# Layer 1 of a four-layer graph network: mixing with the adjacency before the weight product

## What was changed

Mixing comes first: the node rows of a pair are the stationary operand, in four chunks of 128 features, and the turned adjacency (high and low part side by side, 256 columns) moves. The result comes out turned (features on partitions), in two halves, which ScalarE and VectorE add and ScalarE and GpSimd split into high and low; it then goes into the weight product. The transposes of layer 1 are gone. `aggregate(k + 3)` is issued behind `product(k)`. The six setup groups stand one to a slot in slots 14 to 19, and V2's chunks in slots 20, 21, ahead of V3's in 22, 23. `splits` is as before.

```diff
-        nodes = [sb(f"nodes{i}", [P, 2, D], F32R) for i in range(3)]
+        nodes = [sb(f"nodes{i}", [P, 2, D], F32R) for i in range(4)]
...
-        M_SLOT, V3_SLOT, V2_SLOT = 16, 18, 20
-        setup_after = {M_SLOT - 2: (ROW_WEIGHTS,), M_SLOT - 1: (CONST2,),
-                       M_SLOT: (M0, M0 + 1), M_SLOT + 1: (M0 + 2, M0 + 3)}
-        ROW_WEIGHT_SLOTS = range(C + 2, 2 * C + 2)
+        SETUP_SLOT, V2_SLOT, V3_SLOT = 14, 20, 22
+        ROW_WEIGHT_SLOTS = range(C, 2 * C)
...
 # GpSimd
+            def feat_low(k):
+                pool.wait_ge(s["feat_hi"], k + 1)
+                q = slot_pair(k) % IN_FLIGHT
+                nc.gpsimd.tensor_tensor(featT[:, q, L], chunks(row_scratch[:, k % 2, :]), featT[:, q, H].bitcast(F32),
+                                        ALU.subtract).then_inc(s["feat_lo"], 1)
...
             for k in range(SLOTS):
...
+                if 2 <= k < SLOTS - 2:
+                    feat_low(k + 2)
                 for m, c in late_chunks(k):
                     low_chunk(m, c)
...
 # TensorE
-            def support(k, before_chunk=None):
...
-                rows_times(support_ps[k % 2], slot_pair(k), (w_gcn1, w_gcn2, w_gcn3)[slot_step(k)],
-                           before_chunk=before_chunk).then_inc(s["support_mm"], 1)
             def aggregate(k):
...
-                mix(feat_ps[q % IN_FLIGHT], adjT[:, q], nodes[k % 3]).then_inc(s["gcn_mm"], 1)
-            def turn_hidden(k):
-                pe.wait_ge(s["hidden"], hidden_count(k))
-                turn(feat_ps[slot_pair(k) % IN_FLIGHT], row_scratch[:, k % 2, :]).then_inc(s["turn_hidden_mm"], 1)
+                x, aT = slot_nodes(k), adjT[:, slot_pair(k)]
+                for c in range(C):
+                    dst, cols = agg_ps[k % 2][:, c], slice(c * P, (c + 1) * P)
+                    mm(dst, x[:, H, cols], aT, start=True, stop=False)
+                    last = mm(dst[:, 0, :], x[:, L, cols], aT[:, H, :], start=False, stop=True)
+                last.then_inc(s["agg_mm"], 1)
+            def product(k):
...
+                rows_times(product_ps[k % 2], slot_pair(k), (w_gcn1, w_gcn2, w_gcn3)[slot_step(k)]) \
+                    .then_inc(s["product_mm"], 1)
...
             for k in range(2, SLOTS):
-                support(k)
-                if slot_step(k - 2) < GCN_STEPS - 1:
-                    turn_hidden(k - 2)
-                elif turned_after(k) is not None:
-                    turn1(turned_after(k))
-                if k == SLOTS - 2:
-                    turn2(0)
-                    turn2(1)
-                aggregate(k - 1)
-                for group in setup_after.get(k, ()):
-                    setup(group)
+                product(k)
+                if k + AHEAD < SLOTS:
+                    aggregate(k + AHEAD)
+                if setup_at(k) is not None:
+                    setup(setup_at(k))
+                if k in (SLOTS - 3, SLOTS - 2):
+                    turn2(k - SLOTS + 3)
             query(0, 0)
-            aggregate(SLOTS - 1)
 # ScalarE
+            def agg_part(k):
+                wait(act, s["feat_lo"], k - 1)
+                act.wait_ge(s["agg_mm"], k + 1)
+                copy(chunks(row_scratch[:, k % 2, :]), agg_ps[k % 2][:, :, 1, :]).then_inc(s["agg_part"], 1)
+            def feat_high(k):
+                high(feat(slot_pair(k), H), chunks(row_scratch[:, k % 2, :]), s["agg_sum"], k + 1, s["feat_hi"])
 # VectorE
+            def agg_sum(k):
+                part = chunks(row_scratch[:, k % 2, :])
+                dve.wait_ge(s["agg_part"], k + 1)
+                ve.tensor_tensor(part, agg_ps[k % 2][:, :, 0, :], part, ALU.add).then_inc(s["agg_sum"], 1)
```

More of the change, by code:

```diff
@@ L141, in build @@
         bank = [bank01[:, 0:BANK], bank01[:, BANK:]]
-        bank += [ctx.enter_context(nc.psum_tensor(f"bank{i}", [P, BANK], F32))[:] for i in range(2, 8)]
+        bank += [ctx.enter_context(nc.psum_tensor(f"bank{i}", [P, BANK], F32))[:] for i in range(2, 6)]
+        bank67 = ctx.enter_context(nc.psum_tensor("bank67", [P, 2 * BANK], F32))
+        bank += [bank67[:, 0:BANK], bank67[:, BANK:]]
         LEAD = D // 2
@@ L151, in build @@
         aw_ps, bias_hop_ps, edge_const_ps = bank[6:8], bank[5], bank[4][:, 0:1]
-        support_ps, feat_ps, setup_ps = [bank[1], bank[7]], [bank[6], bank[0], bank[2], bank[4]], [bank[3], bank[5]]
+        agg_ps = [b[:].rearrange("p (c a n) -> p c a n", c=C, a=2) for b in (bank01, bank67)]
+        product_ps, setup_ps = [bank[2], bank[4]], [bank[3], bank[5]]
         q2_ps, scores_ps, mix_ps, value_ps = [bank[1], bank[7]], bank[5:7], [bank[0], bank[4]], [bank[2], bank[4]]
@@ L193, in build @@
             gcn_bias_loaded adjT_loaded adjT_hi adjT_lo
-            turn1_mm x1_bias feat_hi feat_lo support_mm node_hi node_lo gcn_mm hidden turn_hidden_mm
+            x1_bias feat_hi feat_lo product_mm node_hi node_lo agg_mm agg_part agg_sum hidden
             x2T_mm x2T_hi x2T_lo x2_bias q2T_mm q2T_hi q2T_lo value_mm value_hi value_lo row_sum2 rowbias2 scores_mm
@@ L238, in build, with setup_at @@
         SETUP_GROUPS = M0 + C
-        M_SLOT, V3_SLOT, V2_SLOT = 16, 18, 20
-        setup_after = {M_SLOT - 2: (ROW_WEIGHTS,), M_SLOT - 1: (CONST2,),
-                       M_SLOT: (M0, M0 + 1), M_SLOT + 1: (M0 + 2, M0 + 3)}
-        ROW_WEIGHT_SLOTS = range(C + 2, 2 * C + 2)
+        SETUP_SLOT, V2_SLOT, V3_SLOT = 14, 20, 22
+        ROW_WEIGHT_SLOTS = range(C, 2 * C)
         KEY_BIAS_SLOTS = range(GROUP_SLOTS + 1, GROUP_SLOTS + 3)
+        def setup_at(k):
+            return k - SETUP_SLOT if 0 <= k - SETUP_SLOT < SETUP_GROUPS else None
         def late_chunks(k):
@@ L264, in hidden_count, with first_slot, slot_nodes @@
             return k // GROUP_SLOTS * (GROUP_SLOTS - IN_FLIGHT) + k % GROUP_SLOTS + 1
-        def turned_after(k):
-            return slot_pair(k + 2) if k + 2 < SLOTS and slot_step(k + 2) == 0 else None
+        def first_slot(q):
+            return q // IN_FLIGHT * GROUP_SLOTS + q % IN_FLIGHT
+        def slot_nodes(k):
+            return nodes[(k + 3) % 4]
+        AHEAD = 3
         block = ctx.enter_context(nc.Block())
@@ L373, in _, with residual_bias @@
                 low_chunk(HOP0, c)
[L375 to L378, removed]
+            def feat_low(k):
[3 more added lines that the diff above has]
+                                        ALU.subtract).then_inc(s["feat_lo"], 1)
+            for p in range(PAIRS - 2):
+                for m, c in gcn_chunks(p):
+                    low_chunk(m, c)
+                if p + 3 == PAIRS:
+                    feat_low(0)
                 inv_std(0, p)
+            feat_low(1)
             pool.wait_ge(s["bias_loaded"], 16 * 2)
-            def residual_bias(p, used, bias, done):
-                pool.wait_ge(used, p + 1)
+            def residual_bias(p, used, count, bias, done):
+                pool.wait_ge(used, count)
                 nc.gpsimd.tensor_tensor(xs[:, p, :], xs[:, p, :], bias[:], ALU.add).then_inc(done, 1)
             for k in range(SLOTS):
+                if k == 1:
+                    feat_low(2)
+                if k == 2:
+                    feat_low(3)
+                if 2 <= k < SLOTS - 2:
+                    feat_low(k + 2)
                 for m, c in late_chunks(k):
@@ L394, in _ @@
                         .then_inc(s["qk3_lo"], 1)
-                if slot_step(k) == 0:
-                    residual_bias(slot_pair(k), s["turn1_mm"], bias_gcn3, s["x1_bias"])
+                if k in (3, 4):
+                    inv_std(0, PAIRS - 5 + k)
+                if slot_step(k) == 1:
+                    q = slot_pair(k)
+                    residual_bias(q, s["node_lo"], first_slot(q) + 1, bias_gcn3, s["x1_bias"])
                 if slot_step(k) == GCN_STEPS - 1:
@@ L399, in _ @@
             for p in range(PAIRS):
-                residual_bias(p, s["row_sum2"], bias_v2, s["x2_bias"])
+                residual_bias(p, s["row_sum2"], p + 1, bias_v2, s["x2_bias"])
                 if p >= 2:
@@ L511, in mix_hop0 @@
                 mix(hop0_ps[p % 2], blocksT[p % 2], nodes[2], start=False).then_inc(s["hop_mm"], 1)
[L513 to L520, removed]
             pe.wait_ge(s["pool_const"], 2)
@@ L547, in _ @@
                     turn_trans(p + 1)
-                if p + 3 == PAIRS:
-                    turn1(0)
                 mix_hop0(p)
@@ L554, in _ @@
                 edge_broadcast(p + 2)
-                if p + 3 == PAIRS:
-                    turn1(1)
-                hop0(p + 2)
-            def support(k, before_chunk=None):
[L561 to L568, removed]
-                rows_times(support_ps[k % 2], slot_pair(k), (w_gcn1, w_gcn2, w_gcn3)[slot_step(k)],
-                           before_chunk=before_chunk).then_inc(s["support_mm"], 1)
+                if p + 3 < PAIRS:
+                    hop0(p + 2)
             def aggregate(k):
@@ L574, in aggregate @@
                 pe.wait_ge(s["node_lo"], k + 1)
-                q = slot_pair(k)
```

(203 more changed lines are left out.)

2 lines of the change are left out of this document (removed).

## What the kernel has to compute

```python
# x (128, 64, 512), adj (128, 64, 64), float32; four layers, each x = layernorm(x + layer(x, adj))
def _gcn_layer(x, adj, W, b):                       # layer 1, three steps
    support = jnp.einsum('bnf,fh->bnh', x, W)
    return jnp.einsum('bnm,bmh->bnh', adj, support) + b
x = relu(_gcn_layer(batch_graph, adj, W1, b1))
x = relu(_gcn_layer(x, adj, W2, b2))
out = _gcn_layer(x, adj, W3, b3)
```

## The kernel as it stood

| what | value |
|---|---|
| median of three runs | 319.45 us |
| the profiled execution, its time | 317.53 us |
| its span, slowest core (1) | 315.7 us |
| PE busy | 303.0 us (96%) |
| DVE, ACT, POOL busy | 222.1, 125.6, 81.2 us |
| chain that ended last | PE 93%, DMA 2%, DVE 2% |

### One profiled run, no edit

How to read it: one execution, slowest core, us unless ns; L and a number is a source line. 1 busy time by engine, 2 the same in 40 slices (tenths; PEclk the granted TensorE clock), 3 DMA queues, 4 the chain that set the end, 5 groups by cost and what they waited for, 6 DMA issues and landing times.

```text
span 315.7 us, 4811 instructions; the slowest of 8 cores (312.4 to 315.7 us)
## 1 busy us (share of the span) xinstructions
PE 303.0 (96%) x1676; PEld 260.8 (83%) x1676; DVE 222.1 (70%) x640; ACT 125.6 (40%) x265; POOL 81.2 (26%) x89
## 2 busy tenths in 40 slices
PE   5898999999999999999999999999999999999990
PEld 5667888888888888888878888889989898999990
DVE  3456476876687676578788234587787878799885
ACT  4440223333334354445632215554333434346443
POOL 3030002210232105962490005443112222211111
PEclk9569799999999999999999999999999999999997
DMA  7994068620400400222234000000000000000113
GB/s 176 292 343 156 1 199 129 205 84 18 134 2 0 133 2 0 60 76 68 87 112 128 7 2 0 0 0 2 2 2 0 0 2 0 3 0 35 49 55 132
DMA packets 13140, 21.30 MB, mean 67 GB/s; under 512 B 2359, under 2 KB 3127, under 8 KB 13116
## 3 DMA queue, kind: packets, MB, share of 16 engines
q1 hardware_dynamic: 13116, 20.99, 22.3%
HBM read 18.89 MB, written 2.10 MB: 66 GB/s over the span
## 4 chain that ended last, share of the span: by engine, by line
PE 93%; DMA 2%; DVE 2%; issue 1%; ACT 1%; SPq 1%
PE bank L425 60%; PE bank L432 11%; PE bank L629 7%; PE bank L415 6%; PE bank L604 3%; DMA raw<-in_L_gnn_Wk_dram 2%; PE bank L652 2%; PE bank L473 1%; PE bank L653 1%; PE bank L474 1%; PE bank L493 0%; DVE xs L1358 0%; ACT xs L807 0%; DVE cols L1052 0%; SPq L278 0%
## 5 line engine op out<-in xcount | busy, mean ns | idle before, releaser
L793 ACT ACTIVATE nodes<-bank 128x512 fp32r<-128x512 f32 x48 | 28.7, 598 | 91.5 <-PE bank L425 77.4
L1039 DVE TENSOR_TENSOR nodes<-bank,nodes 128x512 fp32r<-128x512 f32 x48 | 33.1, 690 | 45.1 <-ACT nodes L793 44.7
L425 PE MATMUL bank<-w_hop_edge_gcn,featT 128*128 128x256 f32 (+3 forms) x300 | 54.1, 335 | 2.5 <-DVE w_hop_edge_gcn L1039 2.5
L425 PE MATMUL bank<-w_hop_q_v_qk,featT 128*128 128x320 f32 (+1 forms) x288 | 55.7, 343 | 0.0
L425 PEld LDWEIGHTS bank<-w_hop_edge_gcn,featT 128*128 128x128 f32 x300 | 47.0, 205 | 9.7 <-issue 3.8
L425 PEld LDWEIGHTS bank<-w_hop_q_v_qk,featT 128*128 128x128 f32 x288 | 46.4, 188 | 4.3
L425 PE MATMUL bank<-w_gcn_v,featT 128*128 128x512 f32 x192 | 47.7, 397 | 0.0
L369 POOL TENSOR_TENSOR cols<-cols 128x1 f32<-128x1 f32 x32 | 18.4, 575 | 110.1 <-DVE cols L1059 110.1
L425 PEld LDWEIGHTS bank<-w_gcn_v,featT 128*128 128x128 f32 x192 | 35.6, 188 | 8.1
L807 ACT ACTIVATE xs<-xs,cols 128x512 f32<-128x512 f32 (+1 forms) x32 | 25.3, 804 | 19.3 <-DVE cols L1064 19.3
L425 PE MATMUL bank<-w_hop_k,featT 128*128 128x512 f32 x96 | 25.6, 415 | 1.1 <-issue 1.1
(11 more groups left out here) (139 smaller groups left out, 465.7 us busy)
## 6 DMA issues: line engine op xcount, KB each, us to landing
raw<-in_L_gnn_Wk_dram SPq DMA_DIRECT2D x12, 256.0 KB, 5.9
raw<-in_L_gnn_W_dram SPq DMA_DIRECT2D x12, 256.0 KB, 4.0
xT_raw<-in_xT_dram SPq DMA_DIRECT2D x8, 256.0 KB, 3.7
xs<-in_x_dram SPq DMA_DIRECT2D x8, 256.0 KB, 6.1
out_dram<-xs SPq DMA_DIRECT2D x7, 256.0 KB, 2.0
raw<-in_L_gnn_Wv_dram SPq DMA_DIRECT2D x4, 256.0 KB, 7.9
raw<-in_L_gnn_Wq_w_dram SPq DMA_DIRECT2D x4, 256.0 KB, 3.5
raw<-in_L_gnn_Wk_w_dram SPq DMA_DIRECT2D x4, 256.0 KB, 3.6
```

Of the source, the lines that this page charges most:

```text
L425: last = mm(dst, featT[:, p % IN_FLIGHT, a, c, :], w[:, b, c, cols], start=c == 0 and i == 0, stop=stop and c == C - 1 and i == 2)
L793: return nc.scalar.activation(dst, src, ACT.Copy)
L1039: ve.tensor_tensor(dst, src, high.bitcast(F32), ALU.subtract).then_inc(done, 1)
```

## A guess before measuring

TensorE was taken to bound layer 1. The terms gave 319.45 - 5.4 + 1.0 + 4.3 = 319.35 us; with about a third of the late part absorbed, 318.0 us was predicted, range 314.4 to 321.2.

## On the chip

New time over old: 1.0278, so slower.

| | before | after |
|---|---|---|
| median | 319.56 us (4 runs, 318.15 to 339.79) | 327.43 us (4 runs, 327.19 to 328.64) |
| span, slowest core | 315.7 us (core 1) | 325.6 us (core 3) |
| PE busy | 303.0 us (96%) | 301.8 us (93%) |
| DVE, ACT, POOL busy | 222.1, 125.6, 81.2 us | 228.7, 139.2, 115.0 us |
| PE's share of the chain of waits | 93% | 73% |

The ratio after to before is 1.0278, 95% interval 1.0243 to 1.0314: slower, and outside the range that was given. Disturbed runs, like the one of 339.79 us, are left out of this and all later ratios, which are not the quotients of the medians given (327.43 / 319.56 is 1.0246). TensorE is busy for less time than before, and the kernel takes longer: the time went into waits.

What follows compares the result with a forecast made beforehand.

Steps and rivals of the forecast that it cites:

- Each of layer 1's 24 slots takes TensorE 3.70 us in place of 3.92: Layer 1's steady slot: without transposes, with eight smaller mixing matmuls at 0.905 us, it takes 3.70 us; gain 5.4 us.
- The wrong count: End of layer 1: splits keep V3 first, so GpSimd's V2 low parts delay product 23 and value2(0); 4.3 us lost.
- The queues of layer 2 probably absorb about a third: Layer 2: its queues probably absorb about a third of the late part, taking 319.35 us to 318.0.
- GpSimd gets one more pass, which still fits 3.70 us: Layer 1's slots: GpSimd's extra pass of 1.28 us beside its weight chunk still fits the 3.70 us slot.
- its case for a slower kernel: VectorE and ScalarE lose 0.2 us in ten slots, the end is not absorbed: 321.3 us; over 0.5% slower 0.20.
- 1 us for the hand-over from layer 0: Layer 0's hand-over: products 2 and 3 wait for a chain over ScalarE, VectorE and GpSimd; 1 us charged.

## Afterwards

### Why the prediction was wrong

The forecast was 318.0 us, 314.4 to 321.2, most likely a gain. Measured were 327.43 us against 319.56, a ratio of 1.0278. The main cause is the order of two late weights, the value weights V2 and V3: V3's chunks were moved behind V2's in the slots, while the list that the waits for copied chunks count by kept V3 first, so GpSimd waited for V3 before it worked on V2. With that list alone put right the changed kernel took 321.21 us, 6.2 us less. With the same two orders, of slots and list, put into the kernel before, that one lost 6.5 us (ratio 1.0204).

- **Each of layer 1's 24 slots takes TensorE 3.70 us in place of 3.92, 5.4 us gained in all.** Right: 3.72 us measured, 5.0 us in 24 slots. The transposes were on the chain, and eight smaller matmuls cost nearly what the like matmuls of layer 2's scores had said.
- **The wrong count costs 4.3 us at the end of layer 1, since GpSimd's low parts of V2 come late and hold up first the last weight product and then layer 2's first value product.** The first half was right. Counted from the end of product 21 (208.05 us), I had GpSimd starting at 1.7 us, its feature low part ending at 6.3 and product 23, the last, starting with it. Measured were 1.7, 5.9 and 6.0 us. The second half had the wrong path. I had the value product wait for all eight low chunks, until 16.4 us. The last chunk did end at 16.4 us, but the product came at 18.75, because the queries ahead of it were later still. VectorE's shift of a pair waited for GpSimd's power and held up the query's low part (2.49 us for TensorE), and after these waits the clock was granted at its lower level, so that 24 queries took 4.6 us in place of 2.8. I had counted no clock at all. The term of 4.3 us measured 6.6 us.
- **"The queues of layer 2 probably absorb about a third."** This step failed, and it moved the forecast from no change to a gain. Nothing was absorbed: 6.6 us of waits and low clock stand in the trace, and mending the list gave 6.2 us back. TensorE was the limit in layer 2 too, with nothing to catch up from.
- **"GpSimd gets one more pass, which still fits 3.70 us", so it was put at no cost.** This is the other step that failed. It fits only as a sum of GpSimd's own time (17.16 us busy of 18 from 125 to 143 us). VectorE instructions that read two inputs from SBUF then took up to 1.8 us, as they ended only after GpSimd's running instruction. At 135.04 us one such instruction started beside a GpSimd pass of 135.01 to 136.31 and took 1.82 us; with GpSimd's weight passes cut to one column it took 0.74 us. VectorE fell behind, and the mixing waited for it, 0.2 to 1.6 us a time. With the list put right and those GpSimd passes cut, the kernel took 317.67 us, 3.5 us less than with the list alone put right. The prediction had at most 2 us for this, only in its case for a slower kernel, and laid it to VectorE's and ScalarE's own passes.
- **1 us for the hand-over from layer 0.** Too small: TensorE waited 1.69 and 0.84 us. Putting VectorE's last transition low part ahead of the steps before it took 1.6 us off these waits. On the five of eight cores that kept the full clock the time from layer 0's end to layer 2's first value product became 1.6 us shorter, but the slowest core's time stayed (ratio 1.0097 with and without).

The sum by parts is -5.0 gained, +6.2 for the list, +3.5 for GpSimd beside VectorE, 4.7 us of 7.9. The remaining 3.2 us are of the size of the 2.5 us of waits at the hand-over and 1.0 us that stayed ahead of the mixing at 169 us. Of these 1.6 us were taken back, on the cores with the full clock; the rest is argued and not shown. The kernel before measured 319.56 us beside the changed one and 318.23 us beside the four further runs, so about 1 us of such a sum is not to be read.

### What to carry to other kernels

When work changes places in one engine's list, look for every count that encodes the order. Here the wrong count showed only as an engine that sat idle until another tile's instruction. It is not safe by itself: V2's waits ask for too much, and V3's for less than V3's own chunks, which went well only because V2's stand ahead of them in GpSimd's list. Price a pass given to GpSimd by what VectorE runs beside it with two inputs in SBUF, and not only by whether it fits GpSimd's time. Where TensorE sets the end on both sides of a stall, take the stall at full length, and with it the chance of a lower clock behind it.

### What the runs showed of the hardware

- VectorE and GpSimd hold each other up only for some operands. With one input in a PSUM bank VectorE's instruction that writes the node rows took 691 ns whatever GpSimd did; its subtraction with both inputs in SBUF, of the same size, took 1.15 to 1.70 us beside a busy GpSimd and 0.84 to 1.37 us beside a lightened one. A GpSimd pass of 1.29 us took 1.75 beside such instructions. The timelines of the kernel after, VectorE and then GpSimd:

```profile
135.04 1.82 DVE L1193 SCALAR_TENSOR_TENSOR aw_rows<-raw,cols,aw_rows 128x512 f32<-128x512 f32 x1
136.78 0.69 DVE L1296 TENSOR_TENSOR bank<-bank,bias_gcn 128x512 f32<-128x512 f32 x1
```

```profile
135.01 1.30 POOL L404 TENSOR_TENSOR xs<-xs,bias_gcn 128x512 f32<-128x512 f32 x1
136.26 1.76 POOL L389 TENSOR_TENSOR featT<-row_scratch,featT 128x512 fp32r<-128x512 f32 x1
```

  VectorE's instruction ends 0.55 us after GpSimd's first pass, and GpSimd's second pass ends 0.46 us later than its own length. The Trainium skill, "SBUF — State Buffer", section "SBUF: two separate sides", says that the pair of ports that both share is an exclusive lock, held for a whole instruction, which a VectorE instruction with two SBUF inputs takes against a GpSimd one that reads SBUF. These runs agree in who is held up and by what operands. The hold is not quite whole here, as VectorE's instruction ended 0.55 us after GpSimd's, less than the 0.74 us that it takes alone.
- TensorE's clock fell from 2.4 to 1.2 GHz behind waits of a few microseconds, and not on every core at the same one. At the end of layer 1 of the changed kernel it fell on all eight cores (granted 0.93 over 210 to 235 us): on two behind a first wait of 2.34 us, on six behind a second of 2.48 or 2.49 us that ended 8.3 us after the first. Behind the hand-over's wait of 1.68 to 1.73 us it fell on one of eight cores in the changed kernel, on four with the list put right and on one with GpSimd lightened too, the slowest; with that wait cut to 0.66 us it fell on none. So the length of the last wait alone does not tell whether it falls.
- What such a fall costs depends on what comes next. At the queries of the changed kernel it cost 1.8 us, and at the weight product of slot 14 1.6 us (124.4 us against 122.8, from layer 0's last first-hop product to layer 2's first value product, on cores of one and the same run). At the hand-over it made a product 1.2 to 1.6 us longer but that stretch mostly only 0.5 us (125.0 against 124.5), since it took the place of the next wait of 0.8 us. As the slowest core is what counts, one core's fall is enough.
